# A selective-scan layer on one core: the convolution folded into the input projection, B replicated by DMA, the gate moved to the end of the front

### What is the reference?

```python
h = relu(adj @ x @ gcn_w + gcn_b)
h = (h - mean(h)) * rsqrt(var(h) + EPS) * ln_g + ln_b
xz = h @ w_in                                  # 128 -> 512
xc, z = xz[:, :256], xz[:, 256:]
xconv = sum(xpad[k:k + L] * conv_w[:, k] for k in range(4)) + conv_b
u = silu(xconv)
dbc = u @ w_xp                                 # 8 columns to dt, 16 of B, 16 of C
dt = softplus(dbc[:, :8] @ w_dt + b_dt)
dA = exp(dt[:, :, None] * A[None])
dBu = dt[:, :, None] * B[:, None, :] * u[:, :, None]
hst = dA * hst + dBu                           # over the 10,000 nodes
y = (hst @ C + u * D_skip) * silu(z)
return y @ w_out
```

### What does the change do?

The four taps are multiplied into the input projection's weights once, on the chip, and the convolution becomes four shifted products that accumulate in PSUM; the last three columns of the previous chunk's normalised rows are kept in front of the new ones. The silu of u reads PSUM. B's 16 rows are stored to DRAM and loaded back to all 128 partitions, two states at a time, into three slots, with the DMAs issued by ScalarE. The drive is written to one pair of PSUM banks instead of two buffers in SBUF, so it waits for the scan before it. The products for dt, B and C follow u's silu; the gate's products and silu come at the end of the front. GpSimd's addition waits for the weighing and for the front's last VectorE operation of the step, no longer for the next scan. C's spreading products are issued one state ahead.

```diff
+BSLOTS = 3
...
-FRONT_ACT = ["h", "square", "lnvar", "rstd", "norm", "norm_hi", "xc0", "xc1", "tap0", "tap1", "u", "gate0", "gate1",
-             "skip0", "skip1", "dt_signed", "bc_hi", "bc_mid", "raw0", "abs0", "raw1", "abs1", "dexp", "one_e", "dln"]
-FRONT_DVE = ["centre", "scaled", "norm_lo", "conv0", "conv1", "conv2", "conv3", "conv4", "conv5",
+FRONT_ACT = ["h", "square", "lnvar", "rstd", "norm", "tail_hi", "tail_lo", "norm_hi", "u0", "u1",
+             "skip0", "skip1", "dt_signed", "b_rows", "bc_hi", "bc_mid", "raw0", "abs0", "raw1", "abs1", "dexp", "one_e", "dln",
+             "gate0", "gate1"]
+FRONT_DVE = ["centre", "scaled", "norm_lo",
              "dt_pair", "bc_rest", "bc_low", "lost", "dt_sum", "dt", "dtu"]
-FRONT_PE = ["gcn", "mean", "var", "xc0", "xc1", "z0", "z1", "dbc", "dt0", "dt1"]
+LAST_FRONT = {2: "centre", 4: "scaled", 5: "norm_lo", 9: "bc_rest", 10: "bc_low", 12: "dt_sum", 13: "dtu"}
+FRONT_PE = ["gcn", "mean", "var", "xc0", "xc1", "dbc", "dt0", "dt1", "z0", "z1"]
...
+        b_dram = nc.dram_tensor("b_dram", (2, NS, CW), F32, kind="Internal").ap()
...
+        b_rep = place("layer1", "b_rep", [P, BSLOTS, 2, CW])
...
-        drive = [pair(f"drive{k}") for k in range(2)]
...
-        b_all = [bank(f"b_all{i}") for i in range(2)]
+        drive = ctx.enter_context(nc.psum_tensor("drive", [P, HALF, CW], F32))
...
-                if m + 1 < NS:
-                    pool.wait_ge(scanned, c * NS + (m + 2))
-                elif nxt is not None:
-                    pool.wait_ge(scanned, nxt * NS + 1)
+                if t is not None and m == 2:
+                    pool.wait_ge(gated, t + 1)
+                if f is not None and m in LAST_FRONT:
+                    pool.wait_ge(front_dve, dve_at(f, LAST_FRONT[m]))
...
+            def store_b(c):
+
+                act.wait_ge(front_act, act_at(c, "b_rows"))
+                if c >= 2:
+                    act.wait_ge(drive_ready, (c - 1) * NS)
+                w = width(c)
+                nc.scalar.dma_start(b_dram[c % 2, :, 0:w], rest_s[32:32 + NS, 0:w]).then_inc(b_stored, 16)
+
+            def load_b(c, m):
+
+                if c is None:
+                    return
+                k = (c * NS + m) // 2
+                act.wait_ge(b_stored, (c + 1) * 16)
+                if k >= BSLOTS:
+                    act.wait_ge(drive_ready, 2 * (k - BSLOTS + 1))
+                w = width(c)
+                nc.scalar.dma_start(b_rep[:, k % BSLOTS, :, 0:w],
+                                    b_dram[c % 2, None, m:m + 2, 0:w].broadcast_to([P, 2, w])
+                                    ).then_inc(b_in[k % BSLOTS], 16)
...
+                    if n % 2 == 1:
+                        load_b(*scan_index(s, f, n + 3))
...
-                        nc.scalar.activation(norm_hi[:, 0:w], h_s[:, 0:w], ACT.Copy).then_inc(front_act, 1)
-                    if n == 6:
+                        if f >= 1:
+                            act.wait_ge(front_pe, pe_at(f - 1, "z1"))
+                        for part in (norm_hi, norm_lo):
+                            if f >= 1:
+                                nc.scalar.activation(part[:, 0:PAST], part[:, CW:CW + PAST],
+                                                     ACT.Copy).then_inc(front_act, 1)
+                            else:
+                                nc.scalar.activation(part[:, 0:PAST], ident[:, 0:PAST], ACT.Copy,
+                                                     scale=0.0).then_inc(front_act, 1)
+                        act.wait_ge(front_act, act_at(f, "tail_lo"))
+                        nc.scalar.activation(norm_hi[:, PAST:PAST + w], h_s[:, 0:w], ACT.Copy).then_inc(front_act, 1)
+                    if n == 7:
                         for h in range(HALF):
                             act.wait_ge(front_pe, pe_at(f, f"xc{h}"))
-
-                            act.wait_ge(conv_tail, f + 1)
-                            nc.scalar.activation(xc[:, h, TAPS - 1:TAPS - 1 + w], misc[h][:, 0:w],
-                                                 ACT.Copy).then_inc(front_act, 1)
-                        for h in range(HALF):
-                            act.wait_ge(front_act, act_at(f, "xc1"))
-                            nc.scalar.activation(u[par][:, h, 0:w], xc[:, h, TAPS - 1:TAPS - 1 + w], ACT.Identity,
-                                                 bias=conv_b_c[:, h:h + 1],
-                                                 scale=conv_w_c[:, h, TAPS - 1:TAPS]).then_inc(front_act, 1)
+                            nc.scalar.activation(u[par][:, h, 0:w], misc[h][:, 0:w], ACT.Silu,
+                                                 bias=conv_b_c[:, h:h + 1]).then_inc(front_act, 1)
+                        nc.scalar.preload_act_table_set(EXP_LN)
                     if n == 8:
-                        act.wait_ge(front_dve, dve_at(f, "conv5"))
-                        nc.scalar.activation(u[par][:, :, 0:w], u[par][:, :, 0:w], ACT.Silu).then_inc(front_act, 1)
-                        for h in range(HALF):
-                            act.wait_ge(front_pe, pe_at(f, f"z{h}"))
-                            if f >= 2:
-                                act.wait_ge(gated, f - 1)
-                            nc.scalar.activation(gate[par][:, h, 0:w], misc[h][:, 0:w], ACT.Silu).then_inc(front_act, 1)
-                        nc.scalar.preload_act_table_set(EXP_LN)
-                    if n == 9:
-                        act.wait_ge(front_act, act_at(f, "u"))
+                        act.wait_ge(front_act, act_at(f, "u1"))
                         for h in range(HALF):
 
                             if f >= 2:
                                 act.wait_ge(projected, f - 1)
                             nc.scalar.activation(ysum[par][:, h, 0:w], u[par][:, h, 0:w], ACT.Identity,
                                                  scale=skip_c[:, h:h + 1]).then_inc(front_act, 1)
-                    if n == 10:
+                    if n == 9:
...
+                        if f >= 1:
+                            act.wait_ge(b_stored, f * 16)
+                        nc.scalar.activation(rest_s[32:64, 0:w], misc[0][32:64, 0:w], ACT.Copy).then_inc(front_act, 1)
...
+                        store_b(f)
...
+                    if n == 13:
+                        for h in range(HALF):
+                            act.wait_ge(front_pe, pe_at(f, f"z{h}"))
+                            if f >= 2:
+                                act.wait_ge(gated, f - 1)
+                            nc.scalar.activation(gate[par][:, h, 0:w], misc[h][:, 0:w], ACT.Silu).then_inc(front_act, 1)
+                        nc.scalar.preload_act_table_set(EXP_LN)
...
-                dve.wait_ge(b_spread, c * NS + (m + 1))
+                k = (c * NS + m) // 2
+                dve.wait_ge(b_in[k % BSLOTS], (k // BSLOTS + 1) * 16)
                 if m == 0:
                     dve.wait_ge(front_dve, dve_at(c, "dtu"))
-
-                if m >= 2 or c >= 1:
-                    dve.wait_ge(scanned, c * NS + (m - 1))
-                w = width(c)
-                nc.vector.tensor_tensor(drive[m % 2][:, :, 0:w], dtu[par][:, :, 0:w],
-                                        b_all[m % 2][:, None, 0:w].broadcast_to([P, HALF, w]),
+                if c == 0 and m == 0:
+                    dve.wait_ge(item_kept, NC)
+
+                if m >= 1 or c >= 1:
+                    dve.wait_ge(scanned, c * NS + m)
+                w = width(c)
+                nc.vector.tensor_tensor(drive[:, :, 0:w], dtu[par][:, :, 0:w],
+                                        b_rep[:, k % BSLOTS, m % 2:m % 2 + 1, 0:w].broadcast_to([P, HALF, w]),
                                         ALU.mult).then_inc(drive_ready, 1)
...
-                                                       drive[m % 2][:, h, 0:w], state[:, m, h:h + 1],
+                                                       drive[:, h, 0:w], state[:, m, h:h + 1],
...
-                        nc.vector.tensor_tensor(norm_lo[:, 0:w], h_s[:, 0:w], norm_hi[:, 0:w].bitcast(F32),
-                                                ALU.subtract).then_inc(front_dve, 1)
-                    if n == 7:
-
-                        dve.wait_ge(front_act, act_at(f, "tap1"))
-                        for k in range(TAPS - 1):
-                            for h in range(HALF):
-                                j = k * HALF + h
-                                if j >= HALF:
-                                    dve.wait_ge(front_dve, dve_at(f, f"conv{j - HALF}"))
-                                nc.vector.scalar_tensor_tensor(
-                                    out=u[par][:, h, 0:w], in0=xc[:, h, k:k + w], scalar=conv_w_c[:, h, k:k + 1],
-                                    in1=u[par][:, h, 0:w], op0=ALU.mult, op1=ALU.add).then_inc(front_dve, 1)
-
-                        dve.wait_ge(front_dve, dve_at(f, "conv5"))
-                        nc.vector.tensor_copy(xc[:, :, 0:TAPS - 1], xc[:, :, w:w + TAPS - 1]).then_inc(conv_tail, 1)
```

(154 more changed lines are left out.)

### What does the profiler show before the change?

The page is one execution under the profiler, slowest core; times in us unless marked ns, Lnnn a source line. Parts: engine busy times, 40 slices in busy tenths (PEclk is TensorE's granted clock), DMA queues, the critical chain, the costliest instruction groups (busy, mean ns, idle before and its releaser), DMA issues. The chain is left out here.

```text
span 3065.2 us, 29041 instructions
## 1 busy us (share of the span) xinstructions
PE 2849.3 (93%) x9873; PEld 1727.6 (56%) x9873; DVE 2747.1 (90%) x2605; ACT 1789.9 (58%) x2427; POOL 812.3 (27%) x374
## 2 busy tenths in 40 slices
PE   8999999999999999999999999999999999999742
PEld 7888888888888884444444444444444444444421
DVE  7888888888888871399999999999999999999998
ACT  6888888888888870355444444444444544445542
POOL 5100000000000002044444444444444444444444
PEclk9999999999999999999999999999999999999855
DMA  9999999999999999776666667666666766675400
GB/s 340 360 365 377 373 365 378 371 368 378 372 367 378 365 327 325 264 243 235 223 232 231 226 233 243 227 231 225 234 231 236 234 229 223 234 240 195 117 7 7
DMA packets 207432, 828.31 MB, mean 270 GB/s; under 512 B 19186, under 2 KB 79524, under 8 KB 206772
## 3 DMA queue, kind: packets, MB, share of 16 engines
q1 hardware_dynamic: 206612, 825.81, 75.3%
q0 software_dynamic: 672, 0.65, 0.1%
HBM read 816.14 MB, written 10.24 MB: 270 GB/s over the span
## 5 line engine op out<-in xcount | busy, mean ns | idle before, releaser
L1048 PE MATMUL acc<-adjb,node_h 128*128 128x512 f32 (+1 forms) x3120 | 1378.5, 590 | 0.0
L466 POOL TENSOR_TENSOR ysum<-ysum,weighted 128x1024 f32<-128x1024 f32 (+1 forms) x320 | 741.8, 2318 | 1148.7 <-DVE hist L869 1104.1
L804 DVE TENSOR_TENSOR adj_lo<-adjb,adj_hi 128x1536 fp32r<-128x1536 f32 (+1 forms) x520 | 888.5, 1728 | 165.8 <-ACT adj_hi L544 161.3
L1048 PEld LDWEIGHTS acc<-adjb,node_h 128*128 128x128 f32 x3120 | 599.9, 193 | 649.7 <-issue 624.4
L544 ACT ACTIVATE adj_hi<-adjb 128x1536 fp32r<-128x1536 f32 (+1 forms) x520 | 745.6, 1452 | 167.5 <-DMA adjb<-in_adj_main 82.3
L869 DVE TENSOR_TENSOR_SCAN hist<-decay,state,drive 128x512 f32<-128x512 f32 (+1 forms) x640 | 793.2, 1278 | 1.8 <-issue 0.4
L602 ACT ACTIVATE decay<-dt,Aneg_c 128x512 f32<-128x512 f32 (+1 forms) x640 | 419.5, 703 | 331.4 <-DVE hist L869 328.0
L1039 PE MATMUL acc<-adj_hi,item_lo 128*128 128x512 f32 (+1 forms) x1560 | 607.8, 390 | 4.7 <-DVE adj_lo L804 4.2
L1040 PE MATMUL acc<-adj_lo,item_hi 128*128 128x512 f32 (+1 forms) x1560 | 599.9, 385 | 0.0
L1041 PE MATMUL acc<-adj_hi,item_hi 128*128 128x512 f32 (+1 forms) x1560 | 599.9, 385 | 0.0
L884 DVE TENSOR_TENSOR weighted<-hist,c_all 128x1024 f32<-128x1024 f32 (+1 forms) x320 | 378.7, 1183 | 5.7 <-PE c_all L1103 5.6
(11 more groups left out here) (128 smaller groups left out, 1703.9 us busy)
## 6 DMA issues: line engine op xcount, KB each, us to landing
adjb<-in_adj_main SPq DMA_DIRECT2D x988, 768.0 KB, 5.8
adjb<-in_adj_last SPq DMA_DIRECT2D x52, 408.0 KB, 4.2
x_in<-in_x SPq DMA_DIRECT2D x19, 256.0 KB, 6.7
x_dram<-x_s SPq DMA_DIRECT2D x19, 256.0 KB, 6.7
x_in<-x_dram SPq DMA_DIRECT2D x19, 256.0 KB, 4.8
out_rows<-x_in SPq DMA_DIRECT2D x19, 256.0 KB, 5.2
node_h<-in_featT SPq DMA_DIRECT2D x3, 1280.0 KB, 9.2
adjr<-in_adj_rest SPq DMA_DIRECT2D x38, 32.0 KB, 5.4
```

The lines of the kernel that those rows point to most:

```text
L466: nc.gpsimd.tensor_tensor(y, y, weighted[m % 2][:, :, 0:w], ALU.add).then_inc(summed, 1)
L804: nc.vector.tensor_tensor(adj_lo[:, slot, :, 0:w], adjb[:, slot, :, 0:w], adj_hi[:, k % SPLIT, :, 0:w].bitcast(F32), ALU.subtract).then_in ...
L1048: ins = nc.tensor.matmul(acc[par][:, 0:w], node_h[:, cols], adjb[:, slot, j, 0:w], start=(t == 0), stop=False)
```

### How long did it take before?

| what | value |
|---|---|
| time, median of 3 | 3068.06 us |
| the profiled execution's time, its span | 3067.31 us, 3065.2 us |
| TensorE busy | 2849.3 us (93%) |
| VectorE busy | 2747.1 us (90%) |
| ScalarE busy | 1789.9 us (58%) |
| GpSimd busy | 812.3 us (27%) |
| scans (640) | 793.2 us busy, 1278 ns each |
| drive, weighted (320 each) | 373.5 and 378.7 us busy |
| convolution's multiply-adds on VectorE (120) | 82.7 us busy, 752 ns each |
| products that spread B, C (320 each) | 125.6 and 124.7 us busy |
| layer 0's fp32r products | 3 groups of 1560 |
| DMA | 270 GB/s over the span |

### What did the forecast say?

VectorE bounds layer 1 before, and TensorE was to bound it after: a round of 84.3 us, 3.2 us less over 17 rounds, 54 us, plus some 6 behind them, giving 3010 us, range 2990 to 3042.

### Faster or slower?

Faster: a run takes 1.2% less time than it did.

The changed kernel takes 3031.61 us, the median of 4 runs (3031.18 to 3032.61), against 3068.17 us before: 36.6 us less, a ratio of 0.9881 with a 95% interval of 0.9864 to 0.9898. The profiled execution's span is 3030.2 us, against 3065.2.

The account below looks back on a forecast made before the run.

Parts of the forecast that it names:

- the likeliest case: Whole kernel: 3010 us, range 2990 to 3042; chances faster 0.87, same 0.04, slower 0.09.
- Layer 1 would gain 54 us over 17 rounds and some 6 behind them: Layer 1: 3.2 us less over 17 rounds, 54 us; two VectorE-only rounds behind the last full aggregation give some 6.
- The round before was put at 87.5 us: Layer 1 before the change: 1400 us taken to hold 16 rounds, each about 87.5 us, at VectorE's pace.
- TensorE would become the bound, at about 84 us: Layer 1's round: TensorE rises 0.5 us to 83.5, VectorE falls to about 82; with mutual waiting a round takes 84.3 us.
- the sum for VectorE: VectorE's round in layer 1: 4.4 us of convolution and copy and 3 us by GpSimd's place go, 1.8 us of waits come.
- four operations of the front: VectorE's front operations in layer 1: four get back 0.2 us each once GpSimd adds while the scan reads PSUM.
- The scan steps: Layer 1's sixteen scans a round: each gets back 0.14 us from GpSimd's place and pays 0.11 for the drive's wait.
- The wait of the drive on the scan just ahead: VectorE in layer 1: the drive now waits for the scan just ahead, costing 0.11 us each, 1.8 us a round.
- TensorE's own work as a second floor under the round: TensorE in layer 1: 83.0 us of own work a round, 4.5 us below VectorE's pace, limits what VectorE's gain can bring.
- GpSimd's new place was counted as a gain of 3 us a round: Layer 1: GpSimd adds while the scan reads PSUM; four front operations and sixteen scans together get back 3 us.
- B's loads would fit: DMA in layer 1: B's loads add 4 MB to 20 MB a round; engines go from 68% busy to about 82%, still fitting.
- Layer 0 was left out of the sum: Layer 0: no change in its time was counted; its 4,680 products in some 1,130 us only priced a product at 0.24 us.

### Why was the prediction right on the whole and wrong in its parts?

The measured 3031.6 us lie in the forecast range of 2990 to 3042, and 21.6 us above the 3010 of the likeliest case. The main cause of the gain is that the convolution left VectorE, the engine that sets layer 1's pace, while TensorE was relieved of B's 16 products in the same round to make room for 18 new ones. Each half alone gains nothing: with layer 0's addresses kept, the fold alone took 3069.3 us (with C's products in their old order too) and B's part alone, with GpSimd's new place, 3086.8 us, against 3067.3 to 3067.5 us for the kernel before beside them, and both together took 3011.3 us. The main cause of the shortfall is 32 bytes in SBUF: with an unused tile in the place of the removed weights, and nothing else altered, the changed kernel went from 3031.6 to 3011.3 us.

**Layer 1 would gain 54 us over 17 rounds and some 6 behind them: the first right, the second not.** The 17 rounds gained 54.3 us, the stretch behind them only 1.6, and the start of layer 1 lost 0.3. The forecast of 3.2 us a round was met (90.95 to 87.75), but by luck: the errors told below cancelled.

**The round before was put at 87.5 us: wrong.** It was read off by taking 1400 us to hold 16 whole rounds. The distance of one operation from itself a round later is 90.95 us before. The busy shares then give TensorE 86.3 us of work a round and not 83.0, and VectorE 90.7.

**TensorE would become the bound, at about 84 us: wrong.** VectorE stayed the bound. After the change it is busy 1370 of 1400 us, and the rest is the 0.11 us after each of 16 scans: 85.9 and 1.8 make 87.7, the whole round. TensorE's work was to grow by 0.5 us a round and fell by 0.6, from 86.3 to 85.7; that lies beneath, and in no steady round does VectorE wait for it. The step that failed is the sum for VectorE, 5.5 us less a round, where 3.2 were measured. The convolution's 4.4 us went, and four operations of the front got back 0.2 us each (from 1.41 to 1.43 us down to 1.22 for three, 0.89 to 0.68 for one), both as forecast. The scan steps were mis-sized. They were to become 0.03 us shorter; a step of scan, drive and weighing went from 4.75 to 4.82 us, and one behind an operation of the front from 4.62 to 4.82. Only the scans in plain steps had met GpSimd's addition before, 8 of 16, so the 0.14 us came back 8 times and not 16. The wait of the drive on the scan just ahead costs 0.19 us a step and not 0.11: the gap of 0.11 us, and the 0.08 us by which the two had overlapped; the forecast had taken its price from a subtraction and the product behind it, which start only 0.03 to 0.04 us after each other's end, and behind a scan, here with a drive that goes to PSUM, the gap is wider. The drive itself went from 1.19 to 1.23 us. Over the 16 steps of a round 2.05 us were lost, where 0.4 had been expected as gained; 4.4 and 0.8 less 2.05 are the 3.2 us measured.

**That the fold needs room on TensorE was in the forecast, with TensorE's own work as a second floor under the round, and the runs show it.** With the convolution folded and B still spread by TensorE, a round took 91.2 us: VectorE had only 86.4 us of work left, TensorE 89.4, and VectorE stood waiting for C's products for 4.4 us a round, 3.6 of them in one piece. C's products were back in their old order there too, but TensorE's 89.4 us alone are more than the 87.75 of a round of the whole change. With B moved and the convolution on VectorE, a round took 92.0 us, since the wait and the slower drive are paid and the 4 us stay.

**GpSimd's new place was counted as a gain of 3 us a round against the kernel before; it is more a condition of the change.** Of the 3 us, 1.9 came: 0.8 from the front's four operations and 1.1 from eight scans. The drive now has two SBUF operands, and the addition could not stay beside it: put back there, it took 3.41 us instead of 2.35, ran into the front's operations, and a round took 93.24 us instead of 87.75, 3115.5 us in all. The Trainium skill, "SBUF — State Buffer", section "SBUF: two separate sides", calls the port pair that VectorE and GpSimd share an exclusive lock, taken by whichever starts first for the whole of its instruction, a VectorE operation counting when it has two SBUF inputs. The trace agrees: the drive that started 0.03 us earlier kept its 1.23 us and the addition grew by 1.06, and the subtraction that came 1.16 us before the addition's end grew by 1.02. The price is a little less than the overlap: 1.06 us for 1.20, 1.02 for 1.16, and in the kernel before 0.19 for 0.32, each time 0.13 or 0.14 short of it. The scan, with its drive in PSUM, kept its 2.44 us beside the addition.

**B's loads would fit: right.** The DMA engines' share rose from 68% to 83% (82 was expected), the 512 KB loads land after 5.5 us, and in the steady rounds no drive waits for one.

**Layer 0 was left out of the sum: wrong, and the largest miss.** The diff has no line in it. It removes a constant of 32 bytes a partition that lay ahead of layer 0's tiles, and thereby moves all of them but adj_lo from multiples of 64 bytes, counted from the start of the allocation, to 32 beyond. The products then start 0.2319 us apart instead of 0.2270, and 4,680 of them end 20.6 us later. The same shift put into the kernel before, and nothing else, took it to 3089.7 us with its layer 1 unaltered. With the tiles alone shifted that are loaded as weights, it took 3094.5 us. Why an address should cost TensorE time stays open.

### What carries over to other kernels?

When two engines stand within 5% of each other, price a move on both before counting it: what one loses must fit on the other, and two halves that are worthless alone can be worth 56 us together. Take the length of a round from the distance of one operation from its next turn, never from a guess at how many rounds a window holds. After any change to the allocation, compare the time of the stages that were not touched; where TensorE sets the pace, try a pad of 32 bytes among the small constants ahead of the tiles that it loads as weights: here it was worth 20 us.

### What did the runs show of the hardware that had not been expected?

- fp32r products of 128 x 128 weights and 512 columns started 0.2270 us apart with all their tiles at multiples of 64 bytes from the start of the allocation, 0.2319 with the weights and one of the two moving tiles 32 bytes beyond, and 0.2333 with the weights alone 32 bytes beyond. No wait shows between them and the granted clock is 1.00 in all of them.
- Between VectorE and GpSimd the loser is whichever starts later. GpSimd's addition lost 1.06 us to an operation of 1.23 us that started 0.03 us ahead of it. The loss is the overlap less 0.13 or 0.14 us, in the three cases measured.
- What a VectorE operation pays for waiting on the one just ahead of it is not one figure: the drive, written to PSUM, starts 0.11 us after a scan's end, and a product in SBUF 0.03 to 0.04 us after a subtraction's, where independent operations overlap by 0.08 us. Whether the scan or the PSUM makes the difference was not tried. In 16 steps a round the drive's wait on the scan came to 3 us.
